# Tile sums stored tile by tile, and added up by bucket 128 tiles at a time

## The chip, the cores and the metric

One core of a Trainium2 chip runs the kernel. The metric is the device time of one execution in microseconds (us), the median of three runs.

## What is computed

A graph network on 12500 nodes with 16 features and 400000 edges. There are three rounds of "gather a node's features for each edge, make a message, add the messages up by the edge's source node":

```python
# layer 0, first and second round: w depends on the edge's 48 attributes
w = relu(edge_attr @ w1 + b1) @ w2 + b2
msg = concat([einsum('ei,eij->ej', x[dst], wa), einsum('ei,eij,ec->ejc', x[dst], wb, sh1)])
out = segment_sum(msg, src, N) / max(count, 1)        # then batch norm
...                                                   # second round: 16 features a message
# layer 1, third round
m = silu(einsum('ei,ej,ijh->eh', h[dst], edge_attr_8, W_msg_tp)) @ W_msg_lin
agg = segment_sum(m, src, N)
u = silu(einsum('ni,nh,ihk->nk', h, agg, W_upd_tp)) @ W_upd_lin
```

What matters here is `segment_sum`: the messages of all edges with the same source node are added.

## The kernel before

**Stages.** A sorting stage writes one record per edge to DRAM, sorted by bucket; a bucket is 125 successive source nodes, and there are B = 100 of them. Each bucket is padded to whole tiles of P = 128 edges. A group is GU = 4 tiles, and there are G = 808 groups. Then come the first pass (`conv_pass`, layer 0, F = 29 sums per node), `nodes_0`, the second pass (`conv_pass`, layer 1, F = 16), `nodes_1`, the third pass (`pass_2`, F = 16) and `nodes_2`, one after the other. An entry of a stage's block waits for all engines to leave the block before it.

**A pass.** For each group SP loads records, ScalarE copies the destination indices to `at` (L1070, L1389), GpSimd gathers the nodes' rows with 4 indirect DMAs (L1041, L1375), TensorE and VectorE make the messages, and TensorE multiplies each tile's messages with a 0/1 matrix `owns` (L1130, L1418), which gives sums by the 128 places of a bucket: one "tile sum" of 128 x F numbers per tile. ScalarE copies the four tile sums of a group to `sums`, and SP stores them to DRAM (L1023, L1359), into `sums0`, `sums1` or `sums2` of shape (G, P, GU * F): place by place, with the four tiles side by side in a place. All engines work on a ring of RING = 4 groups, in a software pipeline written out by hand: `step(n)` of each engine names groups n - 3 to n + 5. Each engine's queue runs in its written order.

**The walk.** `walk` (L75) writes an engine's loop: four bodies of RING groups written out, loops, and four written out bodies at the end. Into it go calls of a hook, one in each of `slices` successive bodies, from body `starts[c]` on, for chunk c. GpSimd and ScalarE have no hook and one loop.

**Adding up.** Class `Totals` adds the tile sums up by bucket into `tot` [100, 128, F]. A chunk is 128 groups, one group on each partition. It is cut into `slices` of the places, 8 in the first pass (16 places, 464 numbers) and 4 in the others (32 places, 512 numbers). In the hook for chunk c and slice s, SP (slot 0 of a body) waits until the chunk's sums are stored and until the addition before it is done (`added`), and loads a slice of 128 partitions x (4 tiles x 464 or 512 numbers) into the one buffer `part` (L806); TensorE (slot 2) multiplies with `owner`, 0/1 by tile and bucket, one product per tile of the group, 4 that add up in PSUM (L812); VectorE (slot 3) adds the result to `tot` (L819). This runs for 6 chunks, 768 groups, while the pass goes on. The last 40 groups are added in `behind`, at the beginning of the node stage behind the pass: a load per slice, all issued at once (L836), 4 products per slice (L843), an addition per slice (L852).

**What follows `behind`.** In `nodes_0` and `nodes_1` VectorE works on `tot` (L919, L1289). In `nodes_2` TensorE waits for the end of `behind` and for 15 small loads of weights, which SP issues after the slices' loads (`block_diagonal`, L1191), and begins with L1498.

```python
part = sbp(f"part{self.tag}", [P, lc, GU, F], F32)
for u in range(GU):
    last = nc.tensor.matmul(ps_of(sh, bank, lc * F), sh.owner[:, c * GU + u, :], part[:, :, u, :],
                            start=(u == 0), stop=(u == GU - 1))
```

## Time and profile before

| | us |
|---|---|
| median of 3 runs | 17177.94 |
| lowest and highest | 17177.6, 17191.55 |
| the profiled execution | 17178.02 |
| its span, first to last instruction | 17176.3 |

| engine | busy us | share of the span |
|---|---|---|
| TensorE products | 12448.1 | 72% |
| VectorE | 9673.0 | 56% |
| ScalarE | 6589.2 | 38% |
| GpSimd | 12332.6 | 72% |

The groups below the page's head name a line, an engine and an operation, what it writes and reads, how often it ran, its busy time and the mean time of one; behind the bar stands the idle time of the engine just before these instructions, and what ended it. "issue" means that the engine waited for nothing that the profile shows. A matrix product in float32 shows as two records.

### The profile page before, as it was taken

What the parts mean: (1) busy time and instruction counts of PE and PEld (TensorE: products, weight loads), DVE (VectorE), ACT (ScalarE), POOL (GpSimd) and SP (SyncE); (2) the same over time, 40 slices, a digit from 0 to 9 for tenths busy, and PEclk for the clock granted to TensorE, in tenths of its full rate; (3) what the DMA queues carried; (4) which work ended last, traced back from release to release, by engine and by line L of the source; (5) the groups of instructions that cost most, each with busy time, mean ns of one, the idle gap of its engine ahead of it and who ended that gap; (6) DMA issues with size and microseconds to landing.
All of it is one profiled execution on the core that took longest, in us unless ns stands there. A gap on an engine that the chain in (4) does not pass through costs nothing. (4 is left out here: it accounts for less than half of the span.)

```text
span 17176.3 us, 269115 instructions
## 1 busy us (share of the span) xinstructions
PE 12448.1 (72%) x65806; PEld 9267.9 (54%) x65806; DVE 9673.0 (56%) x19803; ACT 6589.2 (38%) x19555; POOL 12332.6 (72%) x12947
## 2 busy tenths in 40 slices
PE   5777777765689998998879999999973434434436
PEld 3555555554566666666656666766653333333333
DVE  7554444443566666666566666666654444444444
ACT  0222222222366666666556666666641111111110
POOL 2777777777677777777667777777747777777773
PEclk7555555555577767767767677677665555555555
DMA  1222222222233333333423233233242222222223
GB/s 44 80 84 86 87 86 87 85 87 84 59 59 77 76 59 77 77 59 77 73 48 63 54 62 63 53 63 63 53 58 64 74 64 74 74 64 74 74 64 44
DMA packets 1974493, 1181.77 MB, mean 69 GB/s; under 512 B 1666470, under 2 KB 1838968, under 8 KB 1967544
## 3 DMA queue, kind: packets, MB, share of 16 engines
q0 software_dynamic: 465072, 544.69, 15.3%
q1 hardware_dynamic: 1509292, 635.52, 15.3%
q8 instruction: 61, 1.00, 0.0%
q14 instruction: 68, 0.56, 0.0%
HBM read 787.19 MB, written 391.74 MB: 69 GB/s over the span
## 5 line engine op out<-in xcount | busy, mean ns | idle before, releaser
L1041 POOL DMA_INDIRECT xs_c<-table,at_c x6464 | 6101.0, 944 | 2137.5 <-issue 1864.9
L1118 PE MATMUL ps<-w_part_c,hid_c 97*128 97x320 bf16 x19392 | 4278.6, 392 | 574.3 <-DVE prod_c L1166 562.7
L1375 POOL DMA_INDIRECT ys<-table,at x3232 | 3071.2, 950 | 1141.7 <-issue 881.9
L642 POOL DMA_INDIRECT rec_sorted<-rec,to x3125 | 3032.4, 970 | 1045.3 <-issue 945.7
L1166 DVE TENSOR_TENSOR prod_c<-ps,xs_c 128x640 f32<-128x640 f32 x3232 | 2529.8, 820 | 1605.5 <-DMA xs_c<-table,at_c 1109.1
L1118 PEld LDWEIGHTS ps<-w_part_c,hid_c 97*128 97x128 bf16 x19392 | 2329.3, 125 | 1973.0 <-DVE prod_c L1166 637.6
L1418 PE MATMUL ps<-msg,owns 128*128 128x16 f32 x6464 | 1468.7, 368 | 2393.2 <-ACT sums_sb L1402 2351.5
L1418 PEld LDWEIGHTS ps<-msg,owns 128*128 128x128 f32 x6464 | 1400.6, 320 | 2477.3 <-ACT sums_sb L1402 1252.7
L1174 DVE TENSOR_REDUCE msg_c<-prod_c 128x40 f32<-128x640 f32 (+1 forms) x3232 | 2481.3, 810 | 0.0
L1130 PEld LDWEIGHTS ps<-msg_c,owns_c 128*128 128x128 f32 x12928 | 2193.3, 251 | 456.2 <-DVE msg_c L1181 227.2
L1130 PE MATMUL ps<-msg_c,owns_c 128*128 128x29 f32 (+1 forms) x12928 | 2125.1, 307 | 196.2 <-DVE msg_c L1181 129.5
L695 PE MATMUL ps<-w1s,attr_t 49*128 49x96 f32 x6250 | 1511.8, 425 | 885.5 <-ACT attr_t L614 881.7
L695 PEld LDWEIGHTS ps<-w1s,attr_t 49*128 49x128 f32 x6250 | 1363.4, 323 | 1284.9 <-ACT attr_t L614 1154.5
L1082 ACT ACTIVATE away_c<-iota_p,comp_c 128x128 f32<-128x128 f32 x6464 | 2044.1, 389 | 0.0
L1433 DVE TENSOR_TENSOR prod<-ys,comp 128x512 f32<-128x512 f32 x808 | 567.1, 702 | 2096.2 <-DMA ys<-table,at 2096.0
L1076 ACT ACTIVATE hid_c<-ps 96x1024 bf16<-96x1024 bf16 x1616 | 1633.1, 1011 | 199.5 <-PE ps L1106 199.3
L1389 ACT ACTIVATE at<-comp 128x4 int32<-128x4 f32 x808 | 167.9, 208 | 3653.3 <-DMA comp<-cmp_sorted 3653.2
L749 DVE SCALAR_TENSOR_TENSOR rest<-ps,rec 128x240 f32<-128x240 f32 x1250 | 451.6, 403 | 1923.6 <-ACT rec L624 1923.6
L1067 ACT ACTIVATE comp_c<-recs_c 128x52 f32<-128x52 f32 x1616 | 400.0, 248 | 2591.2 <-DVE msg_c L1174 1241.8
L1106 PE MATMUL ps<-ident_b,recs_c 128*96 128x128 bf16 x12928 | 1287.0, 258 | 98.4 <-DMA recs_c<-rec_sorted 98.4
L1106 PEld LDWEIGHTS ps<-ident_b,recs_c 128*96 128x96 bf16 x12928 | 1081.4, 154 | 137.7 <-issue 137.4
L624 ACT ACTIVATE rec<-ps 128x240 bf16<-128x240 f32 x1250 | 395.4, 368 | 1879.5 <-PE ps L695 1879.5
(233 smaller groups left out, 10964.7 us busy)
## 6 DMA issues: line engine op xcount, KB each, us to landing
recs_c<-rec_sorted SPq DMA_DIRECT2D x1616, 170.0 KB
xs_c<-table,at_c POOLq DMA_INDIRECT x6464
in<-in_ea SPq DMA_DIRECT2D x125, 600.0 KB
ys<-table,at POOLq DMA_INDIRECT x3232
rec_sorted<-rec,to POOLq DMA_INDIRECT x3125
part<-sums SPq DMA_DIRECT2D x48, 1024.0 KB, 5.1
sums<-sums_c SPq DMA_DIRECT2D x808, 58.0 KB
part<-sums SPq DMA_DIRECT2D x48, 928.0 KB
```

Source lines behind the costliest of these rows:

```text
L642: nc.gpsimd.indirect_dma_start(out=rec_rows, out_offset=bass.IndirectOffsetOnAxis(ap=to[:, s, k:k + 1], axis=0), in_=rec[:, s, k, :], in_o ...
L695: last = nc.tensor.matmul(ps[:, 4 + half, t * 2 * HID:(t + 1) * 2 * HID], attr_t[:, half, t * P:(t + 1) * P], w1s[:, :, :].rearrange("k l ...
L1041: nc.gpsimd.indirect_dma_start(out=xs[:, slot, t, :], out_offset=None, in_=tab_d, in_offset=bass.IndirectOffsetOnAxis(ap=at[:, slot, t:t + ...
L1076: nc.scalar.activation(hid[0:2 * HID, half].rearrange("k t w e -> k (t w e)"), ps[0:2 * HID, half, :].bitcast(BF16), ACT.Copy).then_inc(hi ...
L1082: last = nc.scalar.activation(away[:, half, t, :], iota_p[:, :], ACT.Square, bias=comp[:, n[1], t, C_NLO:C_NLO + 1])
L1106: last = nc.tensor.transpose(ps[0:2 * HID, half, :].bitcast(BF16)[:, (2 * t + w) * P:(2 * t + w + 1) * P], recs[:, slot, t, :].bitcast(BF1 ...
L1118: last = nc.tensor.matmul(ps[:, 2 + t, 0:320], hid[:, n[1] % 2, t, part // 2, :], w_part[:, part, :], start=(part == 0), stop=(part == 2))
L1130: last = nc.tensor.matmul(ps[:, 6, u * F:(u + 1) * F], owns[:, half, t, :], msg[:, half, t, M - F:], start=(j == 0), stop=(j == UNIT - 1))
L1166: nc.vector.tensor_tensor(prod[:, q], ps[:, 2 + 2 * q:4 + 2 * q, 0:320].rearrange("p t (j i) -> p t j i", i=I), xs[:, slot, 2 * q:2 * q + ...
L1174: last = nc.vector.tensor_reduce(msg[:, half, 2 * q:2 * q + 2, 0:J], prod[:, q], AX.X, ALU.add)
L1375: nc.gpsimd.indirect_dma_start(out=ys[:, slot, t, :], out_offset=None, in_=tab_d, in_offset=bass.IndirectOffsetOnAxis(ap=at[:, slot, t:t + ...
L1418: last = nc.tensor.matmul(ps[:, 6 + half, u * NS:(u + 1) * NS], owns[:, half, t, :], msg[:, half, t, :], start=(j == 0), stop=(j == UNIT - 1))
```

## The change

The tile sums are stored as (G, GU, P, F): tile by tile, each with its 128 places, so that the DRAM row of a tile is one run. A store of a group (128 partitions, 4 tiles) then writes F numbers at a time in place of 4 F. In the adding up, one tile stands on each partition in place of one group: a chunk is 32 groups (128 tiles), a slice's load is 128 partitions x 464 or 512 numbers, and one product per slice takes the place of four. The first chunk is 8 groups (32 partitions), then come 25 chunks of 32; 25 of the 26 are added in hooks, the last one, 32 groups on 128 partitions, in `behind`. `owner` has 26 columns of buckets in place of 28, and `unit_no`, from which it is made, is filled by two iotas. The slices stay 8, 4 and 4, so there are 200, 100 and 100 hook calls in place of 48, 24 and 24.

```diff
+def chunk_ends(groups):
+    per = P // GU
+    return list(range(groups % per or per, groups + 1, per))
...
-    starts = [(P // RING) * (c + 1) + 2 for c in range(groups // P)] if hook else []
+    starts = [end // RING + 2 for end in chunk_ends(groups)[:-1]] if hook else []
...
-    CH = -(-G // K)
+    first_chunk = chunk_ends(G)[0]
+    K, CH = P, len(chunk_ends(G))
...
-    sum0_d = nc.dram_tensor("sums0", (G, P, GU * F0), F32, kind="Internal").ap()
+    sum0_d = nc.dram_tensor("sums0", (G, GU, P, F0), F32, kind="Internal").ap()
...
-        self.sums = sum_d.rearrange("g l x -> g (l x)")
+        self.sums = sum_d.rearrange("g u l f -> (g u) (l f)")
-        self.run = self.lc * GU * F
+        self.run = self.lc * F
+        self.ends = chunk_ends(sh.G)
...
-        part = sbp(f"part{self.tag}", [P, lc, GU, F], F32)
+        part = sbp(f"part{self.tag}", [P, run], F32)
...
             for k in range(RING):
-                sp.wait_ge(sums_out[k], 16 * (P // RING) * (c + 1))
+                sp.wait_ge(sums_out[k], 16 * (self.ends[c] // RING))
             sp.wait_ge(added, c * slices + s + 1)
-            sp.dma_start(part[:, :, :, :].rearrange("k l u f -> k (l u f)"),
-                         self.sums[c * P:(c + 1) * P, bass.ds(s * run, run)]).then_inc(part_in, 16)
+            sp.dma_start(part[0:rows(c), :], self.sums[self.tiles(c), bass.ds(s * run, run)]).then_inc(part_in, 16)
...
-            for u in range(GU):
-                last = nc.tensor.matmul(ps_of(sh, bank, lc * F), sh.owner[:, c * GU + u, :], part[:, :, u, :],
-                                        start=(u == 0), stop=(u == GU - 1))
-            last.then_inc(part_used, 1)
+            nc.tensor.matmul(ps_of(sh, bank, run), sh.owner[0:rows(c), c, :], part[0:rows(c), :], start=True,
+                             stop=True).then_inc(part_used, 1)
...
-                for u in range(GU):
-                    last = nc.tensor.matmul(ps_of(sh, s, lc * F), sh.owner[0:R, done * GU + u, :], part[:, s, :, u, :],
-                                            start=(u == 0), stop=(u == GU - 1))
-                last.then_inc(last_summed, 1)
+                nc.tensor.matmul(ps_of(sh, s, run), sh.owner[:, last, :], part[:, s, :], start=True, stop=True)\
+                  .then_inc(last_summed, 1)
...
-                    sp.dma_start(sum_d[bass.ds(index(n, -3), 1)].rearrange("o p x -> p (o x)"),
-                                 sums[:, slot].rearrange("p u f -> p (u f)")).then_inc(sums_out[slot], 16)
+                    sp.dma_start(sum_d[bass.ds(index(n, -3), 1)].rearrange("o u p f -> p (o u) f"), sums[:, slot])\
+                      .then_inc(sums_out[slot], 16)
```

The store of `pass_2` changes in the same way.

## Rows read from the trace of the kernel before

**Rows 1.** The page's costliest groups: the gathers of the passes.

```profile
L1041 POOL DMA_INDIRECT xs_c<-table,at_c x6464 | 6101.0, 944 | 2137.5 <-issue 1864.9
L1375 POOL DMA_INDIRECT ys<-table,at x3232 | 3071.2, 950 | 1141.7 <-issue 881.9
```

**Rows 2.** Windows: PE, PEld, DVE, ACT, POOL busy us (instructions), clock, DMA share, GB/s.

```profile
5184.00:5344.00 160.00, 143.81 (x944) 101.08 (x941) 105.29 (x164) 102.70 (x286) 120.83 (x129) 0.84 0.46 105
5360.00:5520.00 160.00, 146.07 (x905) 110.89 (x905) 103.00 (x161) 103.76 (x290) 120.80 (x128) 0.69 0.33 59
...
13700.00:13780.00 80.00, 30.00 (x128) 28.51 (x128) 35.10 (x96) 8.40 (x48) 60.49 (x65) 0.50 0.26 64
```

**Rows 3.** Waits of GpSimd, 8668 to 12720: us in total, times, longest.

```profile
POOL xs_c L1041 <- ACT at_c L1070: 166.1, 75, 131.9
```

**Rows 4.** Timeline, passes one and two: start, duration, instruction, [idle before].

```profile
7847.71 0.19 ACT L1070 ACTIVATE at_c<-recs_c 128x4 int32<-128x4 f32 x1
...
7849.24 0.41 SPq L1013 DMA_DIRECT2D recs_c<-rec_sorted  x1
...
7851.14 0.94 POOL L1041 DMA_INDIRECT xs_c<-table,at_c  x1 [0.30 <-issue]
...
9352.54 0.19 ACT L1070 ACTIVATE at_c<-recs_c 128x4 int32<-128x4 f32 x1
...
9352.99 0.35 SPq L806 DMA_DIRECT2D part<-sums  x1
...
9362.09 0.94 POOL L1041 DMA_INDIRECT xs_c<-table,at_c  x1 [0.30 <-issue]
```

**Rows 5.** Timeline of the three ends of a pass, the work in `behind`.

```profile
8556.45 3.26 SPq L836 DMA_DIRECT2D last<-sums  x8
...
8560.82 49.81 PE L843 MATMUL ps<-last,owner 40*100 40x464 f32 x64 [6.79 <-DMA last<-sums]
...
8610.67 0.64 DVE L852 TENSOR_TENSOR tot<-tot,ps 100x464 f32<-100x464 f32 x1 [5.55 <-PE ps L843]
...
12742.49 1.45 SPq L836 DMA_DIRECT2D last<-sums  x4
...
12775.36 0.69 DVE L852 TENSOR_TENSOR tot<-tot,ps 100x512 f32<-100x512 f32 x1 [6.14 <-PE ps L843]
...
16969.60 1.45 SPq L836 DMA_DIRECT2D last<-sums  x4
...
16974.19 27.62 PE L843 MATMUL ps<-last,owner 40*100 40x512 f32 x32 [6.79 <-DMA last<-sums]
16975.92 2.27 SPq L1191 DMA_DIRECT2D out_d<-in_w_out  x5
...
17002.60 4.56 PE L1498 MATMUL ps<-upd_d,lin_d 80*80 80x512 f32 x6 [0.78 <-DVE tot L852]
```

**Rows 6.** DMA traffic from 8557 to 8576, the remainder's loads of the first pass.

```profile
DMA packets 401, 2.39 MB, mean 126 GB/s; under 512 B 80, under 2 KB 80, under 8 KB 400
```

**Rows 7.** DMA issues: KB each, median us from issue to landing.

```profile
part<-sums SPq DMA_DIRECT2D x48, 1024.0 KB, 5.1
...
out_d<-in_w_out SPq DMA_DIRECT2D x5, 1.0 KB, 6.5
```

**Rows 8.** Timeline: the last hook of the first pass on TensorE.

```profile
8542.35 6.37 PE L812 MATMUL ps<-part,owner 128*100 128x464 f32 x8 [3.44 <-DMA part<-sums]
```

**Rows 9.** SP's DMA queue: packets, MB, share; 5360 to 5800, then 13700 to 14150.

```profile
q1 hardware_dynamic: 71807, 22.91, 22.8%
...
q1 hardware_dynamic: 25920, 5.36, 6.2%
```

**Rows 10.** Timeline of the third pass: a longer gather, and VectorE beside it.

```profile
14126.08 1.46 POOL L1375 DMA_INDIRECT ys<-table,at  x1 [0.30 <-issue]
...
14127.36 0.86 DVE L1444 TENSOR_SCALAR owns<-iota_n,comp 128x128 f32<-128x128 f32 x4
```

**Rows 11.** Windows of L1375, third pass: GpSimd's busy us (gathers), clock, DMA share, GB/s.

```profile
14200.00:14320.00 120.00, 91.04 (x96) 0.60 0.35 99
14320.00:14840.00 520.00, 393.51 (x416) 0.50 0.26 64
```

**Rows 12.** The page's queue of instruction fetches: packets, MB, share of 16 engines.

```profile
q8 instruction: 61, 1.00, 0.0%
```

More of the change, by code:

```diff
@@ L827, in behind @@
         nc, sh, F, lc, run, slices = self.nc, self.sh, self.F, self.lc, self.run, self.slices
-        done = sh.G // P
-        R = sh.G - done * P
-        part = sbp(f"last{self.tag}", [R, slices, lc, GU, F], F32)
+        last = len(self.ends) - 1
+        part = sbp(f"last{self.tag}", [P, slices, run], F32)
         last_in = [semp(f"last_in{self.tag}{s}") for s in range(slices)]
@@ L835, in sync @@
             for s in range(slices):
-                sp.dma_start(part[:, s].rearrange("k l u f -> k (l u f)"),
-                             self.sums[done * P:, s * run:(s + 1) * run]).then_inc(last_in[s], 16)
+                sp.dma_start(part[:, s, :], self.sums[self.tiles(last), s * run:(s + 1) * run]).then_inc(last_in[s], 16)
         def tensor(pe):
```

29 lines of the change are left out of this document (17 added, 12 removed).

## The prediction

> **What bounds the kernel now.** First the page's costliest groups [rows 1], and in them the idle column rather than the busy one: GpSimd's gathers take 944 to 950 ns each, and most of the idle time before them is "issue", gaps in which it waited for nobody. 6464 gathers of the two message passes and 3232 of the third, each with its 0.30 us of gap, are 9696 x 1.25 = 12.1 ms of the 17.2. GpSimd's issue rate is the metronome of the three passes.
>
> Next I ask whether the places that the change touches disturb that metronome. The adding up of tile sums ("the hook") stands in 8 of every 32 loop bodies of the first pass and in 4 of every 32 of the others; a body is 4 groups, 16 gathers. The windows [rows 2] hold one stretch of 160 us with hooks and one without: 129 and 128 gathers, 20.0 us a body in both. GpSimd's waits [rows 3] say the same: from the first gather to nearly the last of the second pass only 75 waits are put down to ScalarE's index tile `at`. They sum to 166 us, of which 131.9 is the stage change in front of the pass, and 74 share 34 us, most of it in its last groups. So the hooks are off the path. How far off is the distance between the write of a group's `at` and the group's first gather [rows 4]: 9.36 us (9352.73 to 9362.09) where no hook is near, 3.24 us (7847.90 to 7851.14) in the tightest hook body that I found. The hooks eat up to 6 us of cover and never all of it.
>
> What isn't covered is the rest of the same sum, between the passes. The last, incomplete chunk of 40 groups is added up after each pass, with GpSimd idle [rows 5]. First pass: loads issued at 8556.45, 32 matrix products (64 records) for 49.81 us, last addition from 8610.67. Second: loads 12742.49, last addition from 12775.36. Third: loads 16969.60, 16 products in 27.62 us, and TensorE's next block from 17002.60. Each lies on the path: VectorE's normalisation, or the last TensorE block, starts when it ends. That is 54.9 + 33.6 + 33.0 = 121 us (each addition's 0.64 or 0.69 us counted in) of pure path, and this is what I expect to change.
>
> **The change part by part.** The profiled execution took 17178.0 us (span 17176.3 and 1.7 around it), 0.1 from the median 17177.9; I work in differences from it.
>
> (a) The remainder. One product per slice in place of four. A product of 464 columns is two records at 49.81/64 = 0.778 us, so 1.56 us; of 512 columns 27.62/32 x 2 = 1.73 us. TensorE in the first remainder: 8 x 1.56 = 12.5 in place of 49.8; in the others 4 x 1.73 = 6.9 in place of 27.6. Before it stands the first load (4.4 and 4.6 us from issue to first product), now 128 partitions of a quarter of the row; I take 3 us, bounds 2 and 5. With TensorE four times faster the loads could be late next. The DMA windows [rows 6] show the old ones (40 partitions): 2.39 MB at 126 GB/s, which TensorE hid. The new ones are 8 x 232 KB = 1.9 MB: at the same 126 GB/s 15.1 us, which is above TensorE's 12.5. In a hook's load, on 128 partitions as the new ones are, 1 MB landed 5.1 us after issue [rows 7], so at least 205 GB/s, and 1.9 MB would take 9.3 us. I take TensorE as the limit: first remainder 3 + 12.5 + 0.3 + 0.64 (the last addition, [rows 5]) = 16.4, up to 18. Before it was 8611.3 - 8556.45 = 54.9. Gain 38 (36 to 40). Second: 3 + 6.9 + 0.3 + 0.7 = 10.9 against 33.6: gain 22.5 (21 to 24). Third: the same sum, but here another wait comes up behind it. TensorE's next product (L1498) waits for 15 weight loads that SP issues after the slices. The last five are issued from 16975.92 to 16978.2 and land 6.5 us after issue by the median [rows 7], so near 16984; before, they were 18 us early. L1498 started at 17002.60. With about a quarter MB less in front of the small loads I take 16983: gain 19.5 (17 to 21.5). Sum: 80 us.
>
> (b) The hook in the loops: as many products and bytes, in 25 chunks in place of 6, so 200 + 100 + 100 hooks in place of 48 + 24 + 24. A hook held TensorE for up to 6.4 us of products and sometimes for a load's landing in front of them [rows 8]; now it holds it for 1 product and a load of a quarter. The additions rise from 96 to 400; each is 0.64 to 0.69 us on VectorE, 304 x 0.66 = 201 us more of it in all, 0.17 us per group in the first pass, where VectorE is 64% busy [rows 2]. SP's wait for `added` now stands in each first slot of a body in the first pass; behind it on SP are the record loads, which run four groups ahead, and the stores. Those waits occur today in 8 successive bodies and the tightest cover stayed above 3 us with four times the product. Cost: nothing, covered by the 9.36 us of [rows 4]; without that cover each hook would cost its product, 400 x 1.6 = 640 us.
>
> (c) The stores. Each group's tile sums go out as 512 pieces of 116 bytes (64 in the later passes) in place of 128 of 464 (256). No row has such a store. The nearest on the issuing side is the record load, 512 pieces too: SP needs 0.41 us for one [rows 4], so a store of as many costs it at most that, covered. For the DMA engines, q1's rows [rows 9] give 0.228 x 16 x 440 us / 71807 = 22 ns per packet in the first pass and 0.062 x 16 x 450 / 25920 = 17 ns in the third. 384 more per group at 17 to 22 ns are 0.4 to 0.5 us of all 16 engines per 5 us: their share rises from 0.33 to about 0.43, and from 0.26 to about 0.34 [rows 2]. Far from full, so the gathers' landing moves by tenths and the cover takes it. Only the last store of each pass is on the path: 3 x 0.7 = 2 us (0 to 4). The Trainium skill speaks against this part (DMA: Bandwidth & Descriptors, Specifications): pieces under 512 B make the engine read, modify and write. The old ones were under it too and cost their 22 ns; what four times as many do no row here shows, and that is the first rival.
>
> (d) The end of the first pass. Its last in-pass chunk now begins at body 196, so hooks 6 and 7 fall into bodies 202 and 203, where no group is left: each is addition, load, product, addition in series, about 0.3 + 3 + 1.6 + 0.7 = 5.6 us, 11 in all. The old end had a hook in body 201, for whose load TensorE stood from 8538.9 to 8542.35 and then worked until 8548.7, in front of the last group's products [rows 8]. With a quarter of load and product some 4 to 8 us of that go. Net cost 4.5 us (0 to 9). In the other passes a chunk needs only bodies 196 to 199, which ends inside the loop: nothing.
>
> (e) Collisions in the third pass. There some gathers take 1.46 us: the one at 14126.08 is still running when VectorE's `owns` compare starts at 14127.36, and the metronome slips by about 0.5 us [rows 10]. In all 3071.2 - 3232 x 0.944 = 20 us. They hang on the phase between the engines, and hooks shift it: a hook window has GpSimd busy for 91.04 of 120 us, one between hooks for 393.51 of 520, or 90.81 per 120 [rows 11]. A longer gather adds to a window only its length times the idle share of 0.244, so 0.23/0.244 = 1 us more per hook chunk. With 25 chunks in place of 6: +19 us if each disturbs as now, less if the lighter hook disturbs less. I take 7 (-5 to +20).
>
> (f) The owner table is 26 columns in place of 28, made in the sorting stage beside GpSimd's scatters; one more iota of under 0.2 us at the very start, ahead of waits for input. Nothing.
>
> Sum: 80 - 2 - 4.5 - 7 = 66.5. 17178.0 - 66.5 = 17111.5; I say 17111.
>
> **The rivals.**
> A. The small stores fill the DMA engines (slower). Place: each store in the passes. What is free in the first pass is 0.67 x 16 x 5 = 54 us of engine time per group, and with the old stores' 128 x 22 ns given back, 56; 512 packets fill it at 110 ns each, and below that the change stays faster. At 120 ns the 16 engines need (61.4 + 23.6)/16 = 5.3 us per group: 0.3 x 808 = 242 us in the first pass, nothing in the third (61.4 + 18.5 is 80, just full), half of the first in the second: 17111 + 363 = 17474. Against it: 17 to 22 ns in [rows 9], five times less.
>
> B. Code fetch at loop changes (slower). Each chunk is a written-out loop of its own; the passes have 12 + 13 + 13 loops now and 26 + 50 + 50 after it, 88 more. The trace has the fetches: 61 packets, 1.00 MB, on a queue of their own [rows 12]. At the first change of the second pass (a hook's load goes out at 9352.99) the cover stayed 9.36 us [rows 4]. The price comes only beyond it: a stop of 11 us at each would let 2 us through 88 times, 176 us, so 17290; below 9 us nothing passes. The Trainium skill has such a stop (Runtime: NRT & Kernel Launch, Instruction fetch mechanics): a taken branch out of the window of two fetched blocks waits for a DMA. The loops here run on into one another, and no stop shows at the six changes of today.
>
> C. The remainder turns from TensorE to its loads, and the collisions rise with the hooks (about same). The loads at 126 GB/s and 5 us for the first give 36 + 21 + 17 = 74; a pass-end cost of 9, stores 4 and collisions of 30 leave 31: 17147.
>
> D. The change does not do what it says in time: if GpSimd's metronome covered the remainders too, nothing would move. [rows 5] exclude that, as no gather runs in them.
>
> **How the numbers follow.** Forecast (17111): 0.82. C: 0.09. A: 0.05. B: 0.04. The bounds of (a) to (e) taken together give 17085 (all of 85, nothing at the ends, fewer collisions) to about 17145; the range 17085 to 17148 takes in C and leaves A and B out. A measurement of this kernel tells 0.2% (34 us) from no change, the border is 17143.6. Faster: 0.82; same: C, 0.09; slower: A and B, 0.09.
>
> **What would show it.** Right, if in the profile after: L1041's and L1375's gathers keep 944 ns and 20.0 us a body; 8, 4 and 4 products of the remainders at 1.56 and 1.73 us; the remainders at 16, 11 and 11 us; L1498 held by a weight load. Wrong in (a), if the products there wait for loads; in (c), if q1's share rises by over 0.15 or `at` comes after the gather; in (e), if L1375's sum grows by over 20 us; in (b) or B, if GpSimd's waits for `at` appear inside the passes.

## The result, and the profile after

| | before | after |
|---|---|---|
| median of 6 runs, us | 17177.77 | 17086.91 |
| lowest and highest | 17175.58 to 17191.55 | 17032.53 to 17090.69 |
| the profiled execution, us | 17178.02 | 17088.85 |
| its span, us | 17176.3 | 17087.1 |

The medians differ by 91 us, where 67 were forecast. The ratio of the times is 0.9941, 95% interval 0.9928 to 0.9954, which is 101 us. It goes by the mean of the runs beside the profiled one, and one of them pulls it: five of the six runs of the kernel after lie between 17084.5 and 17090.7, the sixth took 17032.5. Without that run the same mean gives 0.9948, 90 us. I come back to it.

The two spans differ by 89.2 us. The table cuts both at instructions that each stage has: its first and last gather, the first load of `behind`, its last addition (in the third, the first product of the last stage, L1498, now L1506). Each entry is a difference of two starts or ends in the timeline.

| stretch, us | before | after | change | forecast |
|---|---|---|---|---|
| start to the last scatter of the sorting stage | 4481.8 | 4487.1 | +5.3 | 0 |
| first pass, first to last gather | 4036.0 | 4035.9 | 0 | 0 |
| last gather to the first load of `behind` | 20.6 | 27.3 | +6.7 | +4.5 |
| first remainder | 54.9 | 11.8 | -43.1 | -38 |
| second pass | 4052.5 | 4056.7 | +4.2 | 0 |
| second remainder | 33.6 | 10.3 | -23.3 | -22.5 |
| third pass | 4075.6 | 4065.5 | -10.1 | +7 |
| third remainder | 33.0 | 10.1 | -23.0 | -19.5 |
| last stage from its first product | 173.7 | 169.5 | -4.2 | 0 |

What is left out (between the stages, and the other ends of the passes, for which the forecast has 2 us of stores) changes by -1.7 in all. The sorting stage's five microseconds are no effect of the change: over the kernels below, whose sorting stage is the same, it ends anywhere from 4478 to 4491.

The page after, its gathers and queues; against [rows 1] a gather of the first two passes still takes 944 ns, and the third pass's sum fell by 12.6 us:

```profile
q1 hardware_dynamic: 2483852, 635.54, 18.9%
...
q8 instruction: 121, 1.98, 0.0%
...
L1049 POOL DMA_INDIRECT xs_c<-table,at_c x6464 | 6101.9, 944 | 2104.3 <-issue 1847.0
...
L1383 POOL DMA_INDIRECT ys<-table,at x3232 | 3058.6, 946 | 1121.0 <-issue 868.4
```

The windows of [rows 2], after. Hooks now lie in every stretch; GpSimd still makes 129 gathers in 160 us:

```profile
5184.00:5344.00 160.00, 137.52 (x915) 100.80 (x914) 108.75 (x170) 104.69 (x290) 120.99 (x129) 0.78 0.48 71
5360.00:5520.00 160.00, 135.47 (x911) 100.25 (x910) 107.83 (x169) 104.65 (x288) 120.96 (x129) 0.77 0.48 71
13700.00:13780.00 80.00, 35.05 (x134) 30.15 (x134) 36.92 (x99) 8.40 (x48) 60.50 (x65) 0.50 0.33 74
```

GpSimd's waits after, from 8740 to 12600, inside the second pass (us in total, times, longest). No wait is longer than the 0.3 us gap that every gather has, so nothing in these loops holds the gathers up:

```profile
POOL xs_c L1049 <- issue: 907.0, 2976, 0.3
POOL xs_c L1049 <- ACT at_c L1078: 35.0, 115, 0.3
```

The timeline after, of the three ends of a pass: first the two hooks in bodies where no group is left, then the remainders. They answer to [rows 5]:

```profile
8560.10 1.86 PE L825 MATMUL ps<-part,owner 128*100 128x464 f32 x2 [1.48 <-DMA part<-sums]
...
8562.01 0.64 DVE L831 TENSOR_TENSOR tot<-tot,ps 100x464 f32<-100x464 f32 x1 [4.80 <-PE ps L825]
8562.74 0.35 SPq L821 DMA_DIRECT2D part<-sums  x1
...
8565.50 1.87 PE L825 MATMUL ps<-part,owner 128*100 128x464 f32 x2 [3.53 <-DMA part<-sums]
8567.40 0.64 DVE L831 TENSOR_TENSOR tot<-tot,ps 100x464 f32<-100x464 f32 x1 [4.76 <-PE ps L825]
8568.33 3.68 SPq L847 DMA_DIRECT2D last<-sums  x8
...
8570.99 8.47 PE L852 MATMUL ps<-last,owner 128*100 128x464 f32 x16 [3.63 <-DMA last<-sums]
...
8575.61 4.53 DVE L860 TENSOR_TENSOR tot<-tot,ps 100x464 f32<-100x464 f32 x6 [0.53 <-PE ps L852]
...
12713.46 1.78 SPq L847 DMA_DIRECT2D last<-sums  x4
...
12716.44 6.55 PE L852 MATMUL ps<-last,owner 128*100 128x512 f32 x8 [6.62 <-DMA last<-sums]
...
16907.61 1.78 SPq L847 DMA_DIRECT2D last<-sums  x4
...
16910.76 5.18 PE L852 MATMUL ps<-last,owner 128*100 128x512 f32 x8 [5.67 <-DMA last<-sums]
...
16914.07 2.27 SPq L1199 DMA_DIRECT2D out_d<-in_w_out  x5
...
16917.67 2.35 PE L1506 MATMUL ps<-upd_d,lin_d 80*80 80x512 f32 x6 [1.73 <-DMA out_d<-in_w_out]
```

A quarter of the records took a sixth of the time: 16 records in 8.47 us are 0.53 us each, where 64 in 49.81 were 0.78. The windows of the first remainder say why. The columns are those of [rows 2]; the first of the three last is the granted clock:

```profile
8571.00:8575.00 4.00, 4.00 (x6) 1.58 (x7) 1.20 (x2) 0.00 (x0) 0.00 (x0) 0.50 0.94 323
8575.00:8579.00 4.00, 4.00 (x12) 1.69 (x10) 2.90 (x6) 0.00 (x0) 0.00 (x0) 0.99 0.09 34
```

The granted clock rises from 0.50 (1.2 GHz) to 1.00 (2.4 GHz) after 4 us of products, and the second 4 us hold twice the records. Before, the clock stood at 0.50 through all three remainders, as in the window of the first one:

```profile
8560.50:8611.00 50.50, 49.81 (x64) 18.15 (x64) 4.79 (x8) 0.00 (x0) 0.00 (x0) 0.50 0.18 38
```

The forecast priced every product at the lower level. Which of the two differences (what a product reads, or when) raises it is the first question for the chip.

### The profile page after: what moved, and what is told of

Same layout as the page of the kernel before. It is cut to its first block and busy times, and to the rows that moved or that the text cites. A ratio compares the mean times of both kernels' runs of the same rounds, so it can differ in the third digit from the quotient of the medians.

```text
span 17087.1 us, 272280 instructions
## 1 busy us (share of the span) xinstructions
PE 12297.5 (72%) x65742; PEld 9132.4 (53%) x65742; DVE 9868.8 (58%) x20107; ACT 6614.4 (39%) x19555; POOL 12320.8 (72%) x12948
## 3 DMA queue, kind: packets, MB, share of 16 engines
q14 instruction: 129, 1.06, 0.0%
## 5 line engine op out<-in xcount | busy, mean ns | idle before, releaser
L1126 PE MATMUL ps<-w_part_c,hid_c 97*128 97x320 bf16 x19392 | 4061.6, 377 | 732.9 <-DVE prod_c L1174 719.2
L1126 PEld LDWEIGHTS ps<-w_part_c,hid_c 97*128 97x128 bf16 x19392 | 2248.7, 121 | 2031.1 <-DVE prod_c L1174 794.5
L1426 PEld LDWEIGHTS ps<-msg,owns 128*128 128x128 f32 x6464 | 1449.8, 328 | 2351.1 <-ACT sums_sb L1410 1240.6
L1138 PEld LDWEIGHTS ps<-msg_c,owns_c 128*128 128x128 f32 x12928 | 2101.1, 242 | 435.7 <-DVE msg_c L1189 212.4
L1138 PE MATMUL ps<-msg_c,owns_c 128*128 128x29 f32 (+1 forms) x12928 | 2047.1, 299 | 196.6 <-DVE msg_c L1189 128.6
```

The source lines that it names most:

```text
L1126: last = nc.tensor.matmul(ps[:, 2 + t, 0:320], hid[:, n[1] % 2, t, part // 2, :], w_part[:, part, :], start=(part == 0), stop=(part == 2))
L1138: last = nc.tensor.matmul(ps[:, 6, u * F:(u + 1) * F], owns[:, half, t, :], msg[:, half, t, M - F:], start=(j == 0), stop=(j == UNIT - 1))
L1426: last = nc.tensor.matmul(ps[:, 6 + half, u * NS:(u + 1) * NS], owns[:, half, t, :], msg[:, half, t, :], start=(j == 0), stop=(j == UNIT - 1))
```

## The experiments

Four things were open: how the gain divides between fewer products, wider loads and the clock; whether the small stores cost anything; why the third pass gained; what the clock does in the last stage. Each kernel was timed against the kernel before on the same chip.

### How the remainder's gain divides

The kernel after, with each product of the remainder four times:

```diff
-                nc.tensor.matmul(ps_of(sh, s, run), sh.owner[:, last, :], part[:, s, :], start=True, stop=True)\
-                  .then_inc(last_summed, 1)
+                for again in range(4):
+                    done = nc.tensor.matmul(ps_of(sh, s, run), sh.owner[:, last, :], part[:, s, :], start=True, stop=True)
+                done.then_inc(last_summed, 1)
```

> The changed kernel with each product of the remainders (the adding up after a pass) issued four times in place of once, same result. My account (the gain lies in the remainders): they go back to about 53, 32 and 31 us from 11.8, 10.3 and 10.1, so about 83 us more than the changed kernel, near 17170, and the passes stay as they are. Rival (the gain lies in the loops, or in fewer collisions there): under 15 us more. A further point: in the changed kernel's profile some of these products ran at a granted clock of 1.00; if length of work brings that clock, these longer remainders show it too and come out at 35 to 45 us in the first.

The same, but the four products read 40 of the 128 partitions (`sh.owner[0:40, last, :], part[0:40, s, :]`):

> As the run with each product of the remainders issued four times, but each product reads 40 partitions in place of 128 (so 88 of the last chunk's 128 tiles are left out). There the 64 records of the first remainder took 27.7 us, at the higher clock for the most part, while the 64 of the kernel before, on 40 partitions, took 49.8 at a granted clock of 0.50. Theory P (the number of partitions that the products read decides whether the clock rises): 49.8 us here, 27.6 in the second and third, and about 45 us more than the earlier run with four products. Theory Q (what TensorE did before the stage, or the new loads, decide): 27.7 and 16.1, and the same time as the earlier run.

Measured: 17150.19 us (0.997, 0.9959 to 0.9981) with 128 partitions, 17175.35 (1.0001, 0.9991 to 1.0011) with 40. With 128 the remainders took 31.1, 21.1 and 20.0 us, 40 us more than after in all and not the 83 expected: about half of what four products should have cost is missing. With 40 they took 53.2, 32.7 and 31.6, as Theory P says. The timeline and the window of the first remainder, with 128:

```profile
8574.44 27.74 PE L853 MATMUL ps<-last,owner 128*100 128x464 f32 x64 [3.64 <-DMA last<-sums]
```

```profile
8580.00:8603.00 23.00, 22.19 (x58) 9.19 (x56) 5.20 (x9) 0.00 (x0) 0.00 (x0) 1.00 0.00 0
```

And with 40:

```profile
8571.05 49.81 PE L853 MATMUL ps<-last,owner 40*100 40x464 f32 x64 [3.66 <-DMA last<-sums]
```

```profile
8571.00:8621.00 50.00, 49.81 (x64) 17.93 (x64) 4.57 (x8) 0.00 (x0) 0.00 (x0) 0.50 0.09 29
```

The same loads, the same 64 records of 464 columns, the same work ahead of them, and 27.74 against 49.81 us. Here the number of partitions that a product reads decides whether the clock rises. TensorE was busy for 49.81 us on end at 40 partitions, and the clock never left 0.50. From this the first remainder divides: 54.9 (before), 53.2 with the loads on 128 partitions and the products on 40, 31.1 with the products on 128, 11.8 with a quarter of them. So 1.7 us are the load's, 22 the clock's, 19 the number's, taken in this order. The order matters: at 0.50 the 16 records of after would have taken 12.5 us, as forecast, in place of 8.5. With the number taken first, fewer products give 37 us and the clock only the last 4, and that is the share that the forecast lacked.

The other half alone: the kernel before, with one product in place of four per slice of its remainder:

```diff
-                for u in range(GU):
+                for u in range(1):
                     last = nc.tensor.matmul(ps_of(sh, s, lc * F), sh.owner[0:R, done * GU + u, :], part[:, s, :, u, :],
-                                            start=(u == 0), stop=(u == GU - 1))
+                                            start=True, stop=True)
```

> The kernel before with only the first of the four products of each slice in the remainders; the sums of three tiles in four of the last 40 groups are left out. Loops, stores and loads are those of before. My account: 34 us less in the first remainder (its loads of 40 partitions, 2.39 MB at 126 GB/s, now end it), 22 in the second, 18 in the third, together about 74 less than before, near 17104. Rival (loads on few partitions were the real limit): under 40 us less. Rival (loops): no change. What is left to the changed kernel's time (16 us) would be its fewer collisions (10 us by the two profiles) and its wider loads.

Measured: 17130.7 us (0.996, 0.9946 to 0.9974), 70 us under before on that chip, where 74 were expected. That is the 69.9 us by which its remainders got shorter, and the rival of under 40 us falls. They take 22.2, 14.6 and 14.8 us, more than the 11.8, 10.3 and 10.1 of after. The timeline shows each product waiting for its load:

```profile
8569.24 1.86 PE L843 MATMUL ps<-last,owner 40*100 40x464 f32 x2 [6.66 <-DMA last<-sums]
8571.48 1.86 PE L843 MATMUL ps<-last,owner 40*100 40x464 f32 x2 [0.37 <-DMA last<-sums]
8573.72 1.86 PE L843 MATMUL ps<-last,owner 40*100 40x464 f32 x2 [0.38 <-DMA last<-sums]
```

2.24 us from one to the next are the loads of 40 partitions, the 126 GB/s of [rows 6] made visible once TensorE no longer covers them. After, the loads moved 323 GB/s in the window 8571 to 8575 above. So the one layout gives three things: fewer products, wider loads that keep up with them, and the clock.

### The stores

On the kernel before, only the stores and their layout in DRAM are those of the change (the adding up stays as it was); on the kernel after, only the stores are the old ones, with 464 and 256 bytes a piece:

```diff
-                    sp.dma_start(sum_d[bass.ds(index(n, -3), 1)].rearrange("o p x -> p (o x)"),
-                                 sums[:, slot].rearrange("p u f -> p (u f)")).then_inc(sums_out[slot], 16)
+                    sp.dma_start(sum_d[bass.ds(index(n, -3), 1)].rearrange("o p x -> o (p x)")
+                                 .rearrange("o (u p f) -> p (o u) f", u=GU, p=P), sums[:, slot]).then_inc(sums_out[slot], 16)
```

> The kernel before with each group's tile sums stored in 512 pieces of 116 or 64 bytes, as the changed kernel stores them, and read back as before, so that what is added up are other numbers. My account: the last store of a pass lands up to 1 us later, 0 to 4 us in all; the passes stay at 20.0 us a body, so 17178 to 17182, and plus or minus 10 us from collisions in the third pass if the stores shift the engines' phase. Rival (small stores fill the DMA engines): 360 us more or above.

> The changed kernel with each group's tile sums stored in 128 pieces of 464 or 256 bytes, as before, into the new tensor, so that what is added up are other numbers. My account: 0 to 4 us less than the changed kernel. If the third pass has fewer collisions because of the stores' shape and not because of the hooks', its sum of gathers rises here from 3058.6 to near the 3071.2 of before and the time by up to 10 us; if it stays near 3059, the lighter hooks are the cause.

Measured: small stores on the kernel before, 17215.97 us against 17200.69 on that chip (1.001, 1.0000 to 1.0019), 15 us more. Large ones on the kernel after, 17098.51 (0.9941, 0.9924 to 0.9957): 102 us under before on that chip, where after lies 91 under before on its own, so 11 us less. The rival of 360 us falls. Both differences point the same way, but the times alone can't tell so little, and the traces have to show the place.

In the middle of the passes there is nothing: from the start of the 33rd gather of the first pass to that of the 3169th it takes 3915.5 us before and 3915.7 in `before_small_stores`. At the end of the first pass there is something. From the start of its 3169th gather to the first load of `behind` it takes 101.1 us before and 111.8 in `before_small_stores`; 107.5 after, 109.2 in `after_again` and 98.7 in `after_big_stores`. The rest line up with these: 99.1 and 100.5 in the two other experiments on the kernel before, which keep its large stores, and 104.9 to 113.6 in the six on the kernel after that keep its small stores and its hooks. There SP's issues stand longer, those of other transfers too. From 75 us before the last gather's end to 35 us behind it, 9 of SP's issues take over 0.9 us before and 18 in `before_small_stores`, 14 after and none in `after_big_stores`. The longest of after and one of the same line in `after_big_stores`:

```profile
8516.20 4.26 SPq L1026 DMA_DIRECT2D cmp_sorted<-comp_c  x1
```

```profile
8521.26 0.50 SPq L1026 DMA_DIRECT2D cmp_sorted<-comp_c  x1
```

Such long issues are no matter of small stores alone, as before has one of 4.66 us, but there are more of them with small stores. What they wait for the traces don't show. In the 10 us behind the last gather the granted clock was 0.50 after and 0.85 in `after_big_stores`, so a part of that difference can be the clock's (before and `before_small_stores` have 0.79 and 0.75). I take the small stores to cost about 10 us, under 0.1%, at the end of the first pass, and nothing that shows elsewhere. The queue's rows after, 5360 to 5800 and then 13700 to 14150, which answer to [rows 9]:

```profile
q1 hardware_dynamic: 108768, 28.13, 33.9%
...
q1 hardware_dynamic: 62352, 8.53, 12.0%
```

The mean packet takes 0.339 x 16 x 440 / 108768 = 21.9 ns in the first pass and 0.12 x 16 x 450 / 62352 = 13.9 in the third, against 22 and 17: four times as many pieces of sums, and the packets got no dearer.

### The hooks and the longer gathers of the third pass

In the trace of before 47 gathers of the third pass are longer than 1.05 us, in that of after 20. To see whether the lighter hook is the reason, the kernel after with each product of its hooks four times, so that a hook has as many products as before and there are four times as many hooks:

```diff
-            nc.tensor.matmul(ps_of(sh, bank, run), sh.owner[0:rows(c), c, :], part[0:rows(c), :], start=True,
-                             stop=True).then_inc(part_used, 1)
+            for again in range(4):
+                done = nc.tensor.matmul(ps_of(sh, bank, run), sh.owner[0:rows(c), c, :], part[0:rows(c), :],
+                                        start=True, stop=True)
+            done.then_inc(part_used, 1)
```

> The changed kernel with each hook's product in the passes issued four times, so four times the product work of both kernels in all, and about as long a hook as before, but in 25 chunks. Theory cover (the hooks lie beside GpSimd's gathers): the first two passes stay at 4036 to 4045 us, 20.0 us a body. Theory weight (a heavy hook shifts VectorE against GpSimd in the third pass, which makes longer gathers): the longer gathers rise from 20 to some 60 to 120 and the third pass by 15 to 45 us, all of the loss being there. If the number of hooks and not their length did it, the changed kernel would already have had more of them than before, and here nothing would change.

And the kernel after unchanged, on the same chip:

> The changed kernel, unchanged, as the reference on this chip. On the chip of the last four runs the kernel before took 17200.7 in place of 17177.8, by a pace of GpSimd's gathers 0.15% slower; I expect the same difference of 85 to 105 us here, remainders of about 12, 10 and 10 us, and about 20 longer gathers in the third pass (47 before). One earlier execution in six took 54 us less; if one does here, its clock is of interest.

Measured: 17116.37 us (0.9966, 0.9954 to 0.9979) against 17088.19 (0.995, 0.9934 to 0.9967). In the traces the first pass is 12.7 us longer than in `after_again`, the second 6.7 and the third 15.2. The expectation that all of the loss lies in the third pass missed: of the first pass's 12.7 us, 9.7 lie behind its 3169th gather. Longer gathers of the third pass: 67 against 16. The store experiments fit: 46 with small stores on the kernel before, 20 with large ones on the kernel after, so the stores have no part in it. The other kernels with the light hook and `prod` as it is have 14 to 32.

Where they lie says more. I count a gather to a hook when it begins within 20.5 us behind the issue of the hook's load. Longer gathers in the third pass:

| kernel | hooks x products | in hooks, of gathers | elsewhere, of gathers |
|---|---|---|---|
| before | 24 x 4 | 20 of 386 | 27 of 2846 |
| after | 100 x 1 | 10 of 1603 | 10 of 1629 |
| `after_again` | 100 x 1 | 11 of 1609 | 5 of 1623 |
| `hook4x` | 100 x 4 | 59 of 1589 | 8 of 1643 |

A hook of one product makes hardly more longer gathers than its surroundings have; a hook of four makes 0.6 to 0.8 of one, and then the number counts. The load in `hook4x` is still a quarter of that of before, so the products are enough. More than half of the 47 of before lie outside its hooks; why after has fewer there too stays open. The busy time of the gathers from 12900 to 16850, in turn for before, after and `hook4x`:

```profile
12900.00:16850.00 3950.00, 2990.41 (x3150) 0.52 0.28 70
```

```profile
12900.00:16850.00 3950.00, 2978.66 (x3148) 0.50 0.33 71
```

```profile
12900.00:16850.00 3950.00, 2991.28 (x3146) 0.57 0.33 70
```

What does such a gather meet? The prediction named the `owns` compare beside it [rows 10]. First I moved that compare's table of places to PSUM, so that it has one input in SBUF less:

```diff
+            nc.vector.tensor_copy(ps[:, 1, 0:P], sh.iota_n[:, :]).then_inc(iota_ready, 1)
+            dve.wait_ge(iota_ready, 1)
...
-                    last = nc.vector.tensor_scalar(owns[:, half, t, :], sh.iota_n[:, :],
+                    last = nc.vector.tensor_scalar(owns[:, half, t, :], ps[:, 1, 0:P],
```

> The changed kernel with VectorE's owns compare of the third pass reading its iota from PSUM in place of SBUF, same result. Theory port (a longer gather comes of VectorE's SBUF-to-SBUF compare holding something that GpSimd's descriptor writing needs): the 16 to 20 longer gathers vanish, the third pass falls by 5 to 8 us; the compare itself gets longer, from about 215 ns each to perhaps 250, which VectorE's idle time covers. Rival (the longer gathers come of the DMA queues or of GpSimd itself): still 16 or more.

Measured: 17054.57 us (0.9925, 0.9908 to 0.9942), but its four runs spread from 17027.5 to 17112.6, and the trace, of the slowest, has 23 longer gathers. So the compare isn't it. The lower median comes from two runs near 17028; more on such runs below.

In the timelines one thing does go with a longer gather: VectorE's product of gathered rows and edge attributes, `prod` (128 x 512, two inputs in SBUF), begins up to 0.4 us before it. In the trace of before, 15 gathers began 0.1 to 0.4 us after a `prod`, and all 15 are longer; of 182 that began within 0.1 us behind one, 27 are. In eight other kernels with both inputs in SBUF all 118 that began 0.1 to 0.4 us after a `prod` are longer. One of the 15:

```profile
15071.48 0.69 DVE L1433 TENSOR_TENSOR prod<-ys,comp 128x512 f32<-128x512 f32 x1 [3.56 <-DMA ys<-table,at]
15071.85 1.14 POOL L1375 DMA_INDIRECT ys<-table,at  x1 [0.30 <-issue]
```

The phase between the engines alone could also make such a pattern. To tell the two apart I took one of the two inputs out of SBUF, on both kernels: ScalarE copies a group's 128 x 32 attributes to PSUM, one bank for each slot of the ring.

```diff
+                    nc.scalar.activation(ps[:, 1 + slot, 0:32].rearrange("p (t j) -> p t j", j=8),
+                                         comp[:, slot, :, C_EA8:C_EA8 + 8], ACT.Copy).then_inc(ea_ready, 1)
...
                 nc.vector.tensor_tensor(prod[:, half], ys[:, slot].rearrange("p t (h j) -> p t h j", j=8),
-                                        comp[:, slot, :, C_EA8:C_EA8 + 8].unsqueeze(2).to_broadcast([P, GROUP, NS, 8]),
+                                        ps[:, 1 + slot, 0:32].rearrange("p (t j) -> p t j", j=8)
+                                        .unsqueeze(2).to_broadcast([P, GROUP, NS, 8]),
```

> The kernel after, but in the third pass ScalarE copies the edge attributes of a group (128 x 32) to PSUM, and VectorE's product prod (line 1433) reads them there, so that it has one input in SBUF in place of two. In the traces a gather is longer where prod begins 0.2 to 0.4 us before it. Theory P (the two SBUF inputs of prod hold up the gather's work): longer gathers fall from 20 to 5 or fewer, the third pass from 4065 to 4058 us, and the time by 8. Theory Q (the phase between the engines alone, whatever VectorE reads): 10 to 30 longer gathers remain and the time stays within 10 us of after.

> The same edit on the kernel before, which has 47 longer gathers (19.6 us of the third pass). Theory P: 5 or fewer, the third pass from 4075.6 to about 4056, the time 19 us less. Theory Q: 30 to 60 remain, and the time stays within 10 us of before.

Measured: no longer gather is left in either, 0 for 20 and 0 for 47. In the trace of `before_prod_psum` 24 gathers began 0.1 to 0.4 us after a `prod`, more than the 15 of before, and each took 0.95 us or less; so the phase alone isn't it. One of them:

```profile
13654.82 0.69 DVE L1438 TENSOR_TENSOR prod<-ys,ps 128x512 f32<-128x512 f32 x1
13655.18 0.95 POOL L1376 DMA_INDIRECT ys<-table,at  x1 [0.31 <-issue]
```

Theory P holds for the gathers. The times: 17080.93 us (0.9939, 0.9922 to 0.9955) and 17162.87 (0.9994, 0.9984 to 1.0003). The second is 10 us under before on that chip, where 19 were expected. The first is 92 us under it, where after lies 91 and `after_again` 85 under before on their chips, so the 8 us expected can be neither seen nor denied in the times. The page of the kernel after with `prod` from PSUM:

```profile
L1384 POOL DMA_INDIRECT ys<-table,at x3232 | 3051.7, 944 | 1122.4 <-issue 782.9
```

The mean is back at the 944 ns of the other passes. The 3136 gathers in the middle of the third pass (from the start of the 33rd to that of the 3169th) take 3935.0 us before, 3923.3 after and 3916.9 in `after_prod_psum`; the same number in the first pass takes 3915.5 and 3915.7. A longer gather costs the pass what it is longer: 47 come to 19.6 us, 20 to 7.8. In the trace of `before_prod_psum` the third pass takes 4066.4 us in place of the 4056 expected, since the gathers of every pass take 946 ns there in place of 944, and 3136 x 0.002 = 6 us of the 19 go into that. But this execution took 17188.5 us, the other nine 17160 to 17165, so why the median fell by 10 and not by 19 stays open.

The Trainium skill (SBUF — State Buffer, SBUF: two separate sides) has this rule: a VectorE operation with two inputs in SBUF holds the port pair that it shares with GpSimd against a GpSimd operation that reads SBUF, and whichever comes first blocks the other. The trace agrees where `prod` comes first: up to 0.56 us for a gather that begins behind it, and nothing with an input in PSUM. It doesn't show the other way round: in the trace of before, 635 times `prod` begins while a gather runs, and none of these takes over 0.73 us, where 0.69 is the usual.

### The end of the first pass

Each chunk's hooks begin one body earlier:

```diff
-    starts = [end // RING + 2 for end in chunk_ends(groups)[:-1]] if hook else []
+    starts = [end // RING + 1 for end in chunk_ends(groups)[:-1]] if hook else []
```

> The changed kernel with every hook one body earlier, so that in the first pass one hook (load, product, addition in series) stands behind the last group in place of two. My account of the end of the first pass: from the last gather to the remainder's loads 27.3 us become about 22, so 5.4 us less in all; the passes' pace is the same. Rival (that end waits for the last stores and not for the hooks): no change. A second effect can be in the tail of the second pass, where the last hook moves from body 199 to 198: 0 to 3 us less.

Measured: 17078.23 us (0.9946, 0.9929 to 0.9962), 10 us under `after_again` on the same chip, where 5.4 were expected. From the last gather of the first pass to the first load of `behind` it takes 21.9 us in place of 29.6, so the hooks are on that path, and the rival falls. Its timeline has one hook behind the last group in place of two:

```profile
8552.95 1.87 PE L825 MATMUL ps<-part,owner 128*100 128x464 f32 x2 [2.33 <-DMA part<-sums]
8558.37 9.04 PE L852 MATMUL ps<-last,owner 128*100 128x464 f32 x16 [3.55 <-DMA last<-sums]
```

### The last stage

The stage after the third remainder, 173.7 us before and 169.5 after, is a chain of transposes and products on 80 partitions. Two edits. In the first, the next slice's transpose is put ahead of this slice's products, with a second PSUM bank (`turn(k + 1)` ahead of the products of k). In the second, the left and right inputs of the products of `nodes_1` and `nodes_2` are filled up with zeros to 128 partitions, which changes no sum:

```diff
-        both_d = sbp("both_d", [W, NB * 256], F32)
-        a_t = sbp("a_t", [W, 2, B], F32)
+        both_d = sbp("both_d", [P, NB * 256], F32)
+        a_t = sbp("a_t", [P, 2, B], F32)
...
+            nc.gpsimd.memset(both_d[:, :], 0.0).then_inc(zero, 1)
+            nc.gpsimd.memset(a_t[:, :, :], 0.0).then_inc(zero, 1)
```

> The changed kernel with the transposes of the last stage issued one step ahead, same result. TensorE's step there is 5.09 us, 4.59 of it the six records of L1521 at a granted clock of 0.50. The step falls to about 4.6 + 0.35 us at the same clock, 25 steps, so 3 to 4 us less. Theory P (the clock hangs on how many partitions the products read, here 80): the clock stays at 0.50 though TensorE has hardly a gap. Rival G (the gap in each step keeps the clock low): the clock rises, the steps fall to VectorE's 3.2 us and the stage by 45 us.

> The changed kernel with the products of the second and third node stage read on 128 partitions in place of 80; the 48 further ones hold zeros on both sides, so the result is the same. Theory P: the granted clock rises to 1.00 there; the last stage's steps fall from 5.09 us to VectorE's 3.2, 45 us less, and the second stage's from 2.3 to some 1.3 to 1.8, 12 to 25 us less: together near 17088 - 60 = 17028. Rival Z (rows that hold zeros do not count): no change. The one execution of the changed kernel that took 17032.5 would fit a last stage at the higher clock.

Measured: `turn_ahead` 17068.82 us (0.9931, 0.9915 to 0.9948; 17032.3 to 17095.6), its last stage 155.4 us at a granted clock of 0.52; `k128` 17011.13 (0.9904, 0.9888 to 0.9921; 17007.0 to 17013.3). `turn_ahead` gave more than expected at the same clock: its step fell from 5.09 to 4.43 us, 16 us in 25 steps in place of 3 to 4. TensorE has hardly a gap there, and the clock stayed low, so rival G falls. The line of the products in `nodes_1`, after and in `k128`:

```profile
L1273 PE MATMUL ps<-wd,h_t 80*100 80x320 f32 x100 | 57.5, 742 | 0.2 <-DVE h_t L1327 0.2
```

```profile
L1274 PE MATMUL ps<-wd,h_t 128*100 128x320 f32 x100 | 32.1, 462 | 0.8 <-ACT tab L1289 0.5 <-DVE h_t L1329 0.3
```

In the last stage, windows after (16930 on) and in `k128` (16901 on); again the granted clock is the third number from the end:

```profile
16930.00:17080.00 150.00, 128.59 (x234) 51.85 (x235) 80.17 (x120) 13.82 (x49) 0.00 (x0) 0.50 0.00 0
```

```profile
16901.00:16976.00 75.00, 56.50 (x160) 23.74 (x160) 72.38 (x97) 7.30 (x24) 0.00 (x0) 0.97 0.00 0
```

`nodes_1` falls from 104.4 to 80.7 us and the last stage from 171.4 (`after_again`) to 121.8, by rows of zeros alone. All four runs of `k128` lie within 6.4 us, where after, `after_iota_psum`, `turn_ahead` and `after_prod_psum` each have runs between 17027 and 17036, 30 to 85 us under their others. The last stage at the higher clock would give some 50. That those runs had it isn't shown: none of them is a profiled one.

### All together

> The four edits together on the changed kernel: hooks one body earlier, iota from PSUM, transposes one step ahead, 128 partitions in the node stages; same result. If each gives what is expected alone and Theory P holds: 10 + 6 + 2 + 60 less than the changed kernel, near 17010, which is below both kernels. If zeros do not count: about 17070.

> The best kernel so far (first load ahead, second half of the last stage's products on another bank, 128 partitions in the node stages) with prod's second input in PSUM, and the compare's table back in SBUF. Theory P: 24 longer gathers fall to 5 or fewer and the time to about 16989. Theory Q: 16998 within 8.

What the last text calls "first load ahead" and "second half of the last stage's products on another bank" are the hooks one body earlier and the transposes one step ahead; `best2` is `best` with the compare's table back in SBUF and `prod` reading from PSUM.

Measured: `best` 16998.65 us (0.9897, 0.9881 to 0.9914), `best2` 17002.5 (0.9901, 0.9884 to 0.9917). Both lie under before and after, and `best` 12 us under the lower of its parts, `k128`. `best2` has no longer gather where `best` has 24, and its third pass takes 4060.3 us in place of 4068.2, but the median didn't follow: the expectation of 16989 missed, and medians of two sets of runs, 4 us apart, can't tell 8 us from none.

## Why the prediction was right and wrong

The direction, the place and the order of size held: the gain is the remainders' path. Terms (a) and (e) of the sum failed, and (c) and (d) came out right only together.

(a) The remainders, forecast 80 us, measured 43.1 + 23.3 + 23.0 = 89.4. The mechanism was right and two sizes were off: the product's price, "of 464 columns 1.56 us", which measured 1.06 (4.0 us of the first remainder), and the landing of the last weight load (3.3 us of the third). The price came from products that read 40 partitions, which the clock left at 0.50. First remainder: 8.5 us of products in place of 12.5, and 2.7 us to the first product in place of 3: 11.8 against 16.4. In the second the clock rose only near its end (6.55 us of products against 6.9), and the forecast of 10.9 was close to 10.3. In the third the products took 5.18, and the wait behind them was the one named: L1506 stood 1.73 us for `out_d`. Its load was priced by a landing time of 6.5 us [rows 7]; the last of them was issued by 16916.3 and TensorE went on at 16917.7, so 10.1 in place of 13.4. After, the last five land 1.5 us behind their issue by the median. In `before_rem1`, which keeps the slices' old loads (1.3 MB on 40 partitions) and has a quarter of the products, it is still 6.5, so the old landing time belonged to the loads in front, which the change itself makes wide and quick. The bounds asked what a load might cost, but nowhere what the clock would do.

(b) The loops: right. 20.0 us a body, no wait of GpSimd over 0.3 us inside the second pass. The second pass is 4.2 us longer, but not in its loops: its 3136 gathers in the middle take 3916.5 us in place of 3915.9, and the last 64 take 100.2 in place of 96.6, where the other kernels with the hook of one product have 96.7 to 99.3.

(c) The stores: right in the price per packet (22 ns, with q1's share up by 11 points in the first pass and 6 in the third where 10 and 8 were forecast). Its 2 us at the ends were too few for the first pass: the experiments on the stores put about 10 us there, and what the traces show there are longer issues on SP, not a late last landing.

(d) The end of the first pass: the number was right, 6.7 us for 4.5, inside 0 to 9, and in part by luck. The hooks are on that path, as `starts1` shows, but with large stores the kernel after is 2.4 us shorter there than before, two hooks and all. So, as far as one trace can say it, the lighter hook in front gave back what the two behind cost, and what was measured is the stores' share. Each of the two hooks there takes 5.4 us from product to product (8560.10 to 8565.50), as the 5.6 of the forecast.

(e) The third pass: wrong in sign. Forecast 7 us lost, measured 10.1 gained. The step that failed is "1 us more per hook chunk" times more chunks. It counted hooks, when a hook of one product lengthens hardly a gather (10 in 100 hooks) and one of four does (20 in 24, 59 in 100). The upper end, "+19 us if each disturbs as now", and the chosen 7 both took a hook a quarter as heavy as disturbing a good part as much; the bound of -5 was too near. The cause was misread as well: `prod`, not the `owns` compare beside it, lengthens a gather.

(f) Nothing: right, so far as 5.3 us of the sorting stage's own spread let it be seen.

In terms of the sum: 66.5 forecast, + 9.4 from (a), + 17.1 from (e), - 2.2 from the end of the first pass, + 2 for the stores' own term, + 4.2 from the last stage, - 5.3 and - 4.2 from the sorting stage and the second pass, + 1.7 from the rest, are 89.2. The last stage's 4.2 had no term at all: its first products ran at the clock that the remainder had raised (2.35 us for L1506's six records against 4.56 in [rows 5], 2.66 for the next six).

The rivals. A falls with `before_small_stores`, at 1.001 where it needed 1.02 (its small stores do cost something, about 10 us at the end of the first pass), and with 22 ns where it needed over 110. B falls: the fetches doubled, 61 to 121, and 0.3 us is the longest wait in the pass. C falls in both parts: the loads kept up (323 GB/s where it had 126), and the collisions fell. D falls with the table.

The lower end of the forecast range was 17085; the measured median is just inside it at 17086.9, and the ratio puts the gain at 101 us (79 to 124) of 17178, beyond the 93 that the range allowed. About 10 of the 101 are the one run of 17032.5. The bounds of (a) and (e) were both too tight on the side of the gain.

## What to carry to other kernels

A product's duration in a trace holds for the granted clock that it ran at, and here its number of partitions decided that clock: before a price is carried to a product that reads more partitions, look at the granted clock of both stretches, and where the work on the path reads few partitions, try filling them up, even with zeros. When work on the path shrinks to a quarter, price again what stood behind it (loads, small weights), since their old times were measured under the old traffic. And where periodic extra work disturbs a metronome, bound the effect by its weight and by its number: here a quarter of the weight in four times as many places made fewer disturbances, not more.

## What the runs showed of the hardware

- In these stages the granted clock hangs on how many partitions the products read. 64 records of 464 columns took 49.81 us on 40 partitions, at 0.50 throughout, and 27.74 on 128, at 1.00 after the first few microseconds. 48 partitions of zeros took the last stage from 171 to 122 us.
- After the third remainder raised the clock, the next products, on 80 partitions, still ran at it: the six records of L1506 took 2.35 us in place of 4.56, the six after them 2.66 in place of 4.59.
- A gather of GpSimd that begins just after a VectorE product with two inputs in SBUF takes up to 1.50 us in place of 0.94 (1.46 in [rows 10], where `prod` began at 14126.03; 1.14 in the case shown above). With one of the inputs in PSUM this was gone, 47 to 0 and 20 to 0. With the `owns` compare's table in PSUM instead it stayed, 23.
- With store pieces of 116 and 64 bytes the mean packet of SP's queue took 22 and 14 ns, no more than the 22 and 17 with pieces of 464 and 256.
